# A fused decoder layer: softmax reciprocals turned by VectorE and DMA instead of TensorE, inputs also loaded by channel

**Profiler page.** How to read it: one execution, slowest core, us unless ns; L and a number is a source line. 1 busy time by engine, 2 the same in 40 slices (tenths; PEclk the granted TensorE clock), 3 DMA queues, 4 the chain that set the end, 5 groups by cost and what they waited for, 6 DMA issues and landing times.

```text
span 1128.8 us, 27198 instructions
## 1 busy us (share of the span) xinstructions
PE 1056.8 (94%) x8920; PEld 876.2 (78%) x8920; DVE 825.3 (73%) x3306; ACT 760.3 (67%) x2712; POOL 227.9 (20%) x294
## 2 busy tenths in 40 slices
PE   3479999999999999999999999999999999999983
PEld 2367788887878888887888888787888888787762
DVE  4545678778777878777777877877787787778483
ACT  3457767776766768676776777677677767667360
POOL 2030203131120313121130313113031311301111
PEclk9799999999999999999999999999999999999997
DMA  8761706225070703407060430607052250700000
GB/s 256 89 78 27 104 2 74 41 44 71 2 113 2 85 29 54 61 15 100 2 85 29 65 50 28 86 2 103 11 75 40 41 73 1 104 2 1 11 10 10
DMA packets 95482, 58.65 MB, mean 52 GB/s; under 512 B 5872, under 2 KB 94192, under 8 KB 95344
## 3 DMA queue, kind: packets, MB, share of 16 engines
q1 hardware_dynamic: 94912, 56.92, 33.5%
q10 hardware_dynamic: 432, 0.01, 0.0%
HBM read 40.13 MB, written 16.78 MB: 50 GB/s over the span
## 4 chain that ended last, share of the span: by engine, by line
PE 88%; DVE 6%; ACT 2%; DMA 1%; issue 1%; SPq 1%; POOL 0%; DVEq 0%; POOLq 0%; ACTq 0%
PE proj_bank L868 20%; PE probsT_bank L1002 15%; PE out_bank L1034 12%; PE proj_bank L876 10%; PE proj_bank L966 10%; PE score_bank L991 9%; PE proj_bank L922 4%; PE proj_bank L883 3%; PE score_bank L984 3%; DVE probsT L771 2%; DVE masked L733 1%; PE proj_bank L860 1%; DMA k_st<-parts_dram 1%; ACT probs L583 1%; SPq L400 0%
## 5 line engine op out<-in xcount | busy, mean ns | idle before, releaser
L583 ACT ACTIVATE probs<-masked,neg_max 128x128 f32<-128x128 f32 (+1 forms) x1024 | 457.3, 452 | 249.1 <-DVE neg_max L733 247.3
L771 DVE COPY probsT<-probsT_bank 128x384 f32<-128x384 f32 x512 | 259.7, 549 | 42.9 <-PE probsT_bank L1002 42.8
L733 DVE CUSTOM_DVE_ANT_0 masked<-score_bank,alibi 128x128 f32<-128x128 f32 (+1 forms) x512 | 154.9, 354 | 105.9 <-PE score_bank L991 97.4
L1002 PE MATMUL probsT_bank<-ident,probs 128*128 128x128 f32 x1536 | 218.7, 278 | 4.7 <-ACT probs L583 3.5
L733 DVE CUSTOM_DVE_ANT_0 masked<-score_bank,mask 128x128 f32<-128x128 f32 (+1 forms) x512 | 152.5, 355 | 73.2 <-PE score_bank L984 71.6
L1002 PEld LDWEIGHTS probsT_bank<-ident,probs 128*128 128x128 f32 x1536 | 174.0, 141 | 33.0 <-issue 16.2
L583 ACT ACTIVATION_READ_ACCUMULATOR probs<-masked,neg_max 128x1 f32 x1024 | 198.4, 194 | 0.0
L1034 PE MATMUL out_bank<-probsT,v 128*32 128x256 f32 (+3 forms) x2048 | 146.9, 334 | 9.0 <-DVE probsT L771 8.8
L1034 PEld LDWEIGHTS out_bank<-probsT,v 128*32 128x32 f32 (+1 forms) x2048 | 92.6, 124 | 66.8 <-DVE probsT L771 19.5
L436 POOL COPY recip<-recip_h 128x512 f32<-128x512 f32 x80 | 48.9, 611 | 403.3 <-DVE recip_h L752 394.9
L966 PE MATMUL proj_bank<-wo_s,y2T 128*128 128x256 f32 x512 | 120.2, 379 | 0.7 <-ACT recip L531 0.7
(11 more groups left out here) (111 smaller groups left out, 1944.8 us busy)
## 6 DMA issues: line engine op xcount, KB each, us to landing
parts_dram<-parts SPq DMA_DIRECT2D x32, 384.0 KB, 3.3
q_st<-parts_dram SPq DMA_DIRECT2D x96, 128.0 KB, 5.6
k_st<-parts_dram SPq DMA_DIRECT2D x96, 128.0 KB, 9.7
x_in<-in_x SPq DMA_DIRECT2D x16, 256.0 KB, 3.1
c_in<-in_ctx SPq DMA_DIRECT2D x16, 256.0 KB, 3.1
out<-y_out SPq DMA_DIRECT2D x16, 256.0 KB, 2.2
k<-in_wk SPq DMA_DIRECT2D x1, 1024.0 KB, 8.8
v<-in_wv SPq DMA_DIRECT2D x1, 1024.0 KB, 10.9
```

Of the source, the lines that this page charges most:

```text
L583: done = nc.scalar.activation(probs[:, t % HEAD_SLOTS, lo:hi], masked[:, t % 2, lo:hi], ACT.Exp, bias=neg_max[:, t % 2, q:q + 1], scale=-1 ...
L733: done = nc.vector.tensor_tensor_reduce(out=masked[:, t % 2, lo:hi], in0=score_bank[t % 2][:, lo:hi], in1=(mask1 if kind == 1 else alibi[: ...
L771: nc.vector.tensor_copy(probsT[:, copy_slot(t)], probsT_bank[t % 2][:, 0:SC]).then_inc(turned_copied, 1)
L1002: done = nc.tensor.transpose(probsT_bank[t % 2][:, c * P:(c + 1) * P], probs[:, t % HEAD_SLOTS, c * P:(c + 1) * P], ident[:])
```

**Starting point.**

| | before |
|---|---|
| time, median of 3 (lowest to highest) | 1130.96 us (1128.65 to 1131.32) |
| profiled execution: time, span | 1130.64 us, 1128.8 us |
| TensorE matmul busy (PE) | 1056.8 us, 94% |
| TensorE weight load busy (PEld, beside PE) | 876.2 us, 78% |
| VectorE (DVE) | 825.3 us, 73% |
| ScalarE (ACT) | 760.3 us, 67% |
| GpSimd (POOL) | 227.9 us, 20% |
| DMA moved, mean | 58.65 MB, 52 GB/s |
| the chain that ended last | PE 88%, DVE 6%, ACT 2%, DMA 1% |
| mean granted TensorE clock | 0.983 of full speed |

**Computes.**

```python
def attn(x):                       # 16 heads of 16, rotary factors by head index
    q, k, v = split(x @ W_attn + b_attn)
    att = softmax(mask(rope(q) @ rope(k).T / sqrt(16)))
    return (att @ v) @ W_proj + b_proj
def xattn(x, ctx):                 # 16 heads of 64
    q, k, v = x @ Wq + bq, ctx @ Wk + bk, ctx @ Wv + bv
    w = softmax(q @ k.T / sqrt(64) + causal + alibi)
    return (w @ v) @ Wo + bo
def ffn(x):                        # rows quantised to int8
    s = maximum(max(abs(x), -1), 1e-6) / 127
    return (clip(round(x / s), -128, 127) @ weight_q.T) * s * weight_scale + bias
x = layernorm(x + attn(x))
x = layernorm(x + xattn(x, ctx_1024))
x = layernorm(x + ffn(x))          # x: (16, 256, 256) float32
```

**Modification.** Row sums are inverted as before, but the reciprocals are laid out so that VectorE's transpose of 32x32 blocks puts them by head and token; four DMAs store them to DRAM, and two (a group of 4 heads) or eight (self-attention's 16 heads) DMAs read them back, broadcast over the partitions of their heads. The GpSimd spreading, the transposes on TensorE and the ScalarE copies of it go, and the division comes one to two steps later. x and the context are passed to the kernel also by channel; GpSimd splits them into high and low parts in SBUF, x one body earlier than it is needed. In the SyncE queue, the reciprocals of self-attention go ahead of the stores of query and key parts; the loads of the q stack and k stack are parted by the reciprocals of one cross-attention group. probsT has 10 slots instead of 12, and some units move by a step.

```diff
 UNITS = [
-    (0, "q0", -1), (1, "q1", -1), (3, "m3", -2), (4, "k2", -1), (8, "o2", -2), (9, "xT", 1), (11, "q2", -1),
-    (12, "qq", 1), (13, "q3", -1), (14, "kk", 1), (15, "k3", -1), (16, "v2", -1), (17, "xqT", -2), (19, "n1", 0),
-    (19, "vv", 1), (20, "v3", -1), (21, "ffn", -2), (21, "ctxT", 0), (23, "o1", 0), (24, "m0", -1), (24, "k0", 0),
-    (25, "k1", 0), (27, "m1", -1), (27, "v0", 0), (28, "v1", 0), (29, "x1T", 0), (30, "m2", -1),
+    (0, "q0", -1), (1, "q1", -1), (4, "k2", -1), (9, "o2", -2), (11, "q2", -1), (12, "qq", 1),
+    (13, "q3", -1), (14, "kk", 1), (15, "k3", -1), (16, "v2", -1), (18, "xqT", -2), (19, "vv", 1), (20, "v3", -1),
+    (21, "ffn", -2), (23, "o1", 0), (24, "k0", 0), (25, "k1", 0), (27, "v0", 0), (28, "v1", 0),
+    (29, "x1T", 0),
...
-GROUP_TURNED = {"n1": 8, "m0": 16, "m1": 20, "m2": 24, "m3": -4}
+DIVIDED = {21: 8, 25: 16, 29: 20, 1: -8, 5: -4}
...
-O2_STEPS = (5, 6, 7, 8)
+O2_STEPS = (6, 7, 8, 9)
...
-HEAD_SLOTS, COPY_SLOTS = 4, 12
+HEAD_SLOTS, COPY_SLOTS = 4, 10
...
 def copy_slot(t):
-    t %= STEPS
-    return t % COPY_SLOTS if t < 24 else t % 8
+    return t % STEPS % COPY_SLOTS
...
+            def store_recip(i, first):
+
+                if not head_of(i, first):
+                    return
+                o, k, heads = out_parity(first), kind_of(first), group_heads(first)
+                sp.wait_ge(recip_turned, out_use(i, first)[0] + 1)
+                rows = recip_dram[o].rearrange("h (q b r) -> b (h q) r", q=QT, r=32)
+                for m in range(4):
+                    sp.dma_start(rows[m, 0:2 * heads], recip_t[32 * m:32 * m + 2 * heads, o]).then_inc(recip_stored[k], 16)
+
+            def spread_recip(i, first):
+
+                if not head_of(i, first):
+                    return
+                o, k, heads = out_parity(first), kind_of(first), group_heads(first)
+                sp.wait_ge(recip_stored[k], 64 * groups_done(i, first))
+                rows = recip_dram[o].rearrange("(a e) t -> a (e t)", e=2)
+                parts_of = P // (heads // 2)
+                for m in range(heads // 2):
+                    sp.dma_start(recip[m * parts_of:(m + 1) * parts_of, o], rows[m].partition_broadcast(parts_of)
+                                 ).then_inc(recip_loaded[k and 1 + o], 16)
+
+            def store_parts(i, n):
+
+                b = i + 1
+                wait_alone(sp, parts_ready, PARTS * b + 3 * n + 3)
+                if there(i):
+                    wait_alone(sp, stacks_loaded, 16 * SLOTS * 2 * b)
+                sp.dma_start(parts_dram[n].rearrange("l c p t -> p (l c) t"),
+                             parts[:, n].rearrange("p l c t -> p (l c) t")).then_inc(parts_stored[n], 16)
+
+            def load_stack(i, n):
+
+                b = i + 1
+                st, order = ((q_st, Q_PARTS), (k_st, K_PARTS))[n]
+                wait_alone(sp, parts_stored[n], 16 * b + 16)
+
+                if there(i):
+                    sp.wait_ge(scores_ready, head_of(i, H - 1)[3] + 1)
+                for s in range(SLOTS):
+                    sp.dma_start(
+                        st[s * D1:(s + 1) * D1],
+                        parts_dram[n, order[s]].rearrange("c (h d) t -> d (c h) t", d=D1),
+                    ).then_inc(stacks_loaded, 16)
+
             def body(i):
+                store_recip(i, -4)
                 if there(i + 1) and there(i):
-                    wait_taken(sp, i, "xT", back=1)
                     sp.wait_ge(resid1_ready, i + 1)
                     sp.dma_start(x_in[:], tiles(x[i + 1])).then_inc(x_loaded, 16)
+                if there(i + 2):
+                    wait_alone(sp, xT_split, 2 * (i + 1) + 2)
+                    sp.dma_start(xT_raw[:], tiles(xT_in[i + 2])).then_inc(xT_loaded, 16)
                 if there(i):
                     if there(i - 1):
-                        wait_taken(sp, i, "ctxT", back=1)
-                    sp.dma_start(c_in[:], tiles(ctx_in[i])).then_inc(c_loaded, 16)
+                        wait_alone(sp, cT_split, 2 * (i - 1) + 2)
+                    sp.dma_start(cT_raw[:], tiles(cT_in[i])).then_inc(cT_loaded, 16)
+                spread_recip(i, -4)
+                store_recip(i, 8)
+                spread_recip(i, 8)
...
+                    store_parts(i, 0)
+                    store_parts(i, 1)
+                store_recip(i, 16)
+                spread_recip(i, 16)
+                if there(i + 1):
+                    load_stack(i, 0)
+                store_recip(i, 20)
+                spread_recip(i, 20)
+                if there(i + 1):
+                    load_stack(i, 1)
                 if there(i - 2):
                     sp.wait_ge(ln_steps[2], LN_VECTOR * (i - 2) + LN_VECTOR)
                     sp.dma_start(tiles(out[i - 2]), y_out[:]).then_inc(out_stored, 16)
+                store_recip(i, 24)
+                spread_recip(i, 24)
...
-            def spread(i, first):
-
-                heads = 16 if first % STEPS < H else 4
-                use, _, _ = out_use(i, first)
-                o = out_parity(first)
-                wait_alone(pool, recip_h_ready, use + 1)
-                if not isinstance(use, int) or use > 1:
-                    wait_alone(pool, out_taken, use if heads == 16 else use - 1)
-                nc.gpsimd.tensor_copy(
-                    recip[:, o].rearrange("p (a d) -> p a d", a=2 * heads),
-                    recip_h[:, o, 0:2 * heads].unsqueeze(2).to_broadcast([P, 2 * heads, H * H // heads]),
-                ).then_inc(recip_ready, 1)
+            def split(halves, raw, loaded, steps, b):
+
+                wait_alone(pool, loaded, 16 * b + 16)
+                nc.gpsimd.tensor_copy(halves[0][:], raw[:]).then_inc(steps, 1)
+                wait_alone(pool, steps, 2 * b + 1)
+                nc.gpsimd.tensor_tensor(halves[1][:], raw[:], halves[0][:].bitcast(f32), ALU.subtract
+                                        ).then_inc(steps, 1)
+
+            split(xT_hl, xT_raw, xT_loaded, xT_split, 0)
...
+                    if there(i) and t == 22:
+
+                        if there(i - 1):
+                            wait_done(pool, i, "v3")
+                            wait_done(pool, i, "k3")
+                        split(cT_hl, cT_raw, cT_loaded, cT_split, i)
+                    if there(i + 2) and t == 24:
+
+                        wait_done(pool, i, "vv")
+                        split(xT_hl, xT_raw, xT_loaded, xT_split, i + 2)
...
-                if what == "xT":
-                    act.wait_ge(full, before + 1)
-                    nc.scalar.copy(xT_hl[0][:], pb[:].rearrange("p (k t) -> p k t", k=KC)).then_inc(xT_high, 1)
-                elif what in GROUP_TURNED:
-                    act.wait_ge(full, before + 1)
-                    nc.scalar.copy(recip[:, out_parity(GROUP_TURNED[what])], pb[:]).then_inc(taken, 1)
...
-                elif what in ("ctxT", "x1T"):
+                elif what == "x1T":
                     act.wait_ge(full, before + 1)
-
-                    dst = cT_hl[0] if what == "ctxT" else x1T_hl[0]
-                    nc.scalar.copy(dst[:], pb[:].rearrange("p (k t) -> p k t", k=KC)).then_inc(high_ready, 1)
+                    nc.scalar.copy(x1T_hl[0][:], pb[:].rearrange("p (k t) -> p k t", k=KC)).then_inc(high_ready, 1)
...
-                if what == "xT":
-
-                    dve.wait_ge(xT_high, i + 2)
-                    nc.vector.tensor_tensor(xT_hl[1][:], halves, xT_hl[0][:].bitcast(f32), ALU.subtract
-                                            ).then_inc(taken, 1)
-                elif what in ("ctxT", "x1T"):
-                    high, low = cT_hl if what == "ctxT" else x1T_hl
-                    dve.wait_ge(high_ready, 2 * i + (1 if what == "ctxT" else 2))
+                if what == "x1T":
+                    high, low = x1T_hl
+                    dve.wait_ge(high_ready, i + 1)
...
+                    dst = recip_h[:, o].rearrange("p (j e g q) -> p g e j q", e=2, g=2, q=QT)[:, h // 8]
+                    done = nc.vector.reciprocal(dst, of.rearrange("p (e j) q -> p e j q", e=2))
...
+                    dst = recip_h[:, o, 0:2 * size].rearrange("p (e j q) -> p e j q", e=2, q=QT)
+                    done = nc.vector.reciprocal(dst, of.rearrange("p (j e) q -> p e j q", e=2))
                 if last:
                     done.then_inc(recip_h_ready, 1)
-
-            def divide_values(i, what):
-
-                first = GROUP_TURNED[what]
-                o = out_parity(first)
-                wait_taken(dve, i, what)
+                    dve.wait_ge(recip_h_ready, use + 1)
+                    nc.vector.transpose(recip_t[:, o], recip_h[:, o]).then_inc(recip_turned, 1)
+
+            def divide_values(i, first):
+
+                o, k = out_parity(first), kind_of(first)
+                size = 16 if k == 0 else 4
+                rounds = groups_done(i, first) if k == 0 else (groups_done(i, first) + 1) // 2
```

(117 more changed lines are left out.)

**Outcome.** The kernel now needs 2.0% more time.

The changed kernel takes 1153.28 us (median of 4, 1149.24 to 1158.93) against 1131.14 us before: a ratio of 1.0204, 95% interval 1.0155 to 1.0252. It is 22 us slower; the whole interval lies above 1, but it does not settle whether the loss is 2%. TensorE's busy time did fall; its idle time rose by more.

What follows compares the result with a forecast made beforehand. The prediction took TensorE, busy for 94% of the span, to bound the kernel: 1131 us, less 49 for removed transposes, plus 8 for waits, gives 1090 us, range 1076 to 1114.

Steps and rivals of the forecast that it cites:

- TensorE was the bound and its transposes were on the chain: On TensorE, seven groups of four transposes per batch element, 0.44 us each, leave the chain: 49 us less.
- The step that failed first: Cross-attention's second group: store 2.2 us, load 3.1 us, with issue 7 to 9 us, fitting in about 11 us.
- The step that failed second: Before self-attention's scores: k stack issued at about 592, landing near 601.7 after 9.7 us, just when scores begin, 601.58.
- the allowance of 0.5 us a body: Per body, for the k stack's timing and TensorE catching up with VectorE and ScalarE: 16 x 0.5 = 8 us back.
- The rival that I gave a chance of 0.10: SyncE queue: round trips and k stack queue up, VectorE holds TensorE 4 us a body: 1146 us; slower, chance 0.10.

Runs made afterwards that it cites:

- The input half alone: The kernel before with x and the context passed by channel and split by GpSimd, probsT with 10 slots, reciprocals still turned by TensorE: 1122.34 us.

**Why the prediction was wrong.**

The prediction was 1090 us, from 1076 to 1114, and faster; the change made the kernel slower, from 1131.1 to 1153.3 us.

**Main cause.** Self-attention's first scores wait for the k stack in every body. Its six loads stand in the SyncE queue behind the round trip of the reciprocals of cross-attention's second group, and that round trip stands behind the q stack's 768 KB. TensorE waited 53.1 us for the k stack where it had waited 12.4. The wait for copies of probabilities, taken up below, added 13.7 us. TensorE's busy time fell by 40.3 us, its idle time rose by 61.1. With that group's transfers alone left out (its division takes old values) the kernel takes 1103.8 us: the round trip in that place costs 49.5 us. About 6 of them I put down to matmuls at the lower clock, by an estimate: without those transfers TensorE's busy time is 1010.2 us instead of 1016.5. In the changed kernel the granted clock was 0.53 to 0.72 in the 5 us behind seven waits of 3.04 to 4.86 us, and 1.00 behind seven of 0.99 to 2.26 us. Moving the k stack alone, with all work kept, makes it 1123.4 us (issued while the stores are under way) or 1179.7 us (issued ahead of the stores): the order of transfers in one queue moves the time by 56 us. Even the best of these orders is 19.6 us above the kernel that leaves the group's transfers out; there VectorE waits for the spread values (42.3 us in all) and TensorE for VectorE.

**What held: TensorE was the bound and its transposes were on the chain.** Seven groups of four transposes go per batch element (of 16), 0.44 us each on the chain; I put their removal at 7 x 16 x 0.44 = 49 us. With the second group's transfers left out and one GpSimd operation moved, most bodies take 61.6 us instead of 64.9: 3.3 us, where 7 x 0.44 = 3.1 was the term. The gain was there in the steady bodies; it was given back. Over the whole run that kernel is 40.5 us faster than before and not 49, for the first bodies do not gain: from the first scores of the first body to those of the second it takes 49.2 us, 44.7 before. The cause of that stays open.

**The step that failed first: the round trip.** I took a store's landing, 2.2 us, from a row where little was ahead of it, summed 7 to 9 us for the trip from inverting to spread values, and set the k stack's issue 5.2 us behind the inversion. That row says nothing of a store behind the q stack. In the body of the changed kernel whose first scores are at 615 us, the stores' way took 4.75 us instead, and the k stack was issued 7.4 us behind the inversion. In the median over bodies the queue waited 3.4 us for these stores behind the q stack, and 1.1 us where only the stores of query and key parts stood ahead. Each store is 1 KB; the queue ahead of it is its price.

**The step that failed second: the time at which the k stack is wanted.** I set its issue at 592 and its landing at 601.7 against scores at 601.58, read from the kernel before, and called it just in time. That was already no margin. And a body with less work comes to its end sooner: from inverting the second group (its reciprocal starts) to the wanted scores it was 14.8 us before (586.80 to 601.58) and 13.2 us after (598.77 to 612.01), for two of the removed groups of transposes had stood between. So in that body the issue came 2.2 us later than assumed and the need 1.6 us sooner; the landing, 8.9 us behind the first issue and not 9.7, gave 0.8 back. With the 0.1 us by which the landing was late already, that is 3.1 of the 3.2 us that TensorE waited there. The mis-sized term of the sum is the allowance of 0.5 us a body, 8 us in all, for this and for waits on VectorE and ScalarE: the k stack alone took 39 us in the 15 bodies behind the first, 2.6 us each.

**The rival that I gave a chance of 0.10** was that the round trips and the k stack queue behind one another and VectorE holds TensorE for 4 us a body: 1146 us. The queueing came, at 1153 us, but TensorE waited for the stack itself and not through VectorE, whose waits for the spread values were 22.4 us in the whole run, 3.7 at the longest. So it is in part luck that its figure is near. A landing time within 0.2 us of the moment it is needed should have had far more than one chance in ten of being late.

**What I had not seen: VectorE held by GpSimd.** VectorE's last quantising operation starts while GpSimd adds a bias, and takes 1.25 us on average instead of 0.55; the copies of probabilities behind it come later, and TensorE waits 1.34 us a body there, 0.34 before. Before, the quantising was over 3 us ahead of that sum (567.49 to 570.97). Two parts of the change bring them together. Measured from the GpSimd operation ahead of the sum, the quantising starts 3.3 us later, for its norm is one step later, and the sum 0.6 us sooner, for the spreading that stood right before it is gone. With the second group's transfers left out, letting GpSimd's sum wait for the end of the quantising brought 1103.8 down to 1090.6 us. This was not what made the changed kernel slower, but there it hid 13 us of the gain; in the changed kernel itself the sum was not moved.

**The halves.** The input half alone, on the kernel before, gave 1122.3 us: 8.6 us of its 14 us. TensorE's wait for the copies of probabilities grew there by 0.44 us a body, the time of one of the two groups of transposes removed. So the loss is that of the reciprocals' half, which was not run alone.

**What to carry to other kernels.**

When a wait that an engine made by itself is replaced by a trip through a queue, price the trip with the transfers that stand ahead of it in that queue and have not landed, not with the landing time of a free store, and list what stands behind it: the costliest victim here was a load that the change did not touch, parted from its neighbour. A shorter body also moves every deadline forward, so a transfer that lands "just in time" by the old trace is late in the new one. When a step of one engine is moved or work is taken off it, look at which operations of another engine its next ones now overlap.

**What the runs showed of the hardware.**

- Four stores of 1 KB took 1.1 us (behind 768 KB of stores issued 1.5 us before), 3.4 us (behind 768 KB of stack loads issued 1.3 us before) and 6.9 us (right behind 1.5 MB of stack loads) until the queue could go on, medians of twelve bodies.
- A 128x512 operation of VectorE that took 0.43 us took 1.37 us when it began 0.38 us behind the start of a 1.47 us operation of GpSimd.
- A wait of 3.2 us on TensorE was followed by 4 us with a granted clock of 0.57. It fell only after work had resumed at 615.2 us (1.00 in the wait and from 615 to 616 us, 0.78 from 616 to 617, 0.50 from 617 to 618): matmuls of 256 columns were 0.21 us apart at the lower clock, 0.12 us on either side. Seven waits of 3.04 to 4.86 us in that kernel were followed by a lower clock, seven of 0.99 to 2.26 us were not.
